# A four-layer graph attention network on one core: layer preparation by pairs of blocks, with statistics, row factors and first loads placed elsewhere

### Which function is being tuned?

```python
h = relu(layernorm(x)); x = x + L0(h, adj)   # 1 head of 256, no weights
h = relu(layernorm(x)); x = x + L1(h, adj)   # two attentions in a row, 4 heads of 64, elu
h = relu(layernorm(x)); x = x + L2(h, adj)   # 8 heads of 32, bias from pairs of curvatures
h = relu(layernorm(x)); x = x + L3(h, adj)   # 4 heads of 64, plus a projection of h

def attention(h, adj, W, a_i, a_j):          # the common form, per head
    v = h @ W
    e = leaky_relu(v @ a_i [:, None] + v @ a_j [None, :], 0.2)
    e = where(adj > 0, e, -big)              # L3: scores * adj, then nonzero ones
    return softmax(e, axis=1) @ v            # L2: softmax over axis 0 of the pairs
# L2 adds gate * sum_f wc[h, f] * |curv[i, f] - curv[j, f]| to e
# L3 adds bias, h @ proj_w.T and proj_b to the result
```

### Which lines change?

`prepare` is rewritten. It works on pairs of blocks, in straight code where it had loops on the engines; a PSUM tile holds the two transposes, and one copy takes both out.

- L0 has no product with the identity: the normalised rows go straight to `hs`, and TensorE computes only the two attention terms from the transposes.
- Row statistics (`bn_stats`) are taken in the attention phase that writes x, for all layers but the first, which takes them in four parts as x arrives.
- Sums of the values are taken inside the block loop and finished by eight accumulating matmuls. L2's curvature bounds and L3's bias are computed in the loop too.
- The first tile of row factors (and of raw terms in L3) is made in SBUF by TensorE: a column broadcast as the stationary operand times the identity, copied out by ScalarE. Later tiles are still loaded.
- The first ring of adjacency blocks is loaded in `prepare`. The phase no longer waits for values and row factors to land; `attend` waits, by quarters, on semaphores that outlive the phase.
- L2's values lose their column of ones (which nothing multiplied).

```diff
@@ prepare, sync and gpsimd
+            else:
+                for k in range(len(s_in)):
+                    sp.dma_start(adj[:, k, :], layer["adj_t"][k * P:(k + 1) * P, 0:IT]).then_inc(s_in[k], 16)
...
-                sp.dma_start(layer["aux"][part].rearrange("b p c -> p b c"), hs[:, part, :]).then_inc(s_out, 16)
+                sp.dma_start(layer["aux"][part].rearrange("b p c -> p b c"), hs[:, part, 0:CX]).then_inc(s_aux[k], 16)
...
-                sp.wait_ge(s_out, 16 + 16 * 4 + 32 * FK + 16 * nh)
-            else:
-                sp.wait_ge(s_out, 16 * 4 + 16 * (FK + first))
+                sp.wait_ge(s_out, 16 + 16 * FK + 16 * nh)
...
+                pool.dma_start(irow[k * FR:(k + 1) * FR, :], fit[0:FR, first + k, :]).then_inc(s_irow, 16)
@@ prepare, scalar
+            def normalise(b):
+                out = hs[:, b, 0:F] if plain else rows[:, b // 2 % 2, b % 2, :]
...
+            def keep_projected(k):
+                act.wait_ge(s_p, k + 1)
+                act.copy(hs[:, 2 * k:2 * k + 2, :], ps[:, 2 + 2 * (k % 2):4 + 2 * (k % 2), 0:C]).then_inc(s_hs, 1)
...
+            def keep_broadcast(target, first):
+                for h in range(nh):
+                    for c in range(BW):
+                        n = first + h * BW + c
+                        act.wait_ge(s_bc, n + 1)
+                        act.copy(target[:, 0, h, c * BANK:(c + 1) * BANK], ps[:, n % 8, :]).then_inc(s_be, 1)
@@ prepare, tensor
+                        if plain:
+                            b = 2 * k + e
+                            ins = pe.matmul(ps[:, 2, 2 * b:2 * b + 2], columns[c], wcat[:, c, :], start=c == 0, stop=c == KC - 1)
+                        else:
+                            ins = pe.matmul(ps[:, 2 + 2 * (k % 2) + e, 0:C], columns[c], wcat[:, c, :],
+                                            start=c == 0, stop=c == KC - 1)
...
+            def broadcast(columns, first):
...
+                            ins = pe.matmul(ps[:, n % 8, i * P:(i + 1) * P], columns[:, h, b:b + 1].broadcast_to([P, P]),
+                                            ident[:], start=True, stop=True)
...
+                for t in range(NB // 4):
+                    ins = pe.matmul(ps[:, 1, 0:F], ones[:], vparts[:, t, :], start=t == 0, stop=t == NB // 4 - 1)
@@ prepare, vector
+            for k in range(NQ):
+                copy_turned(k)
+                if fresh and k % 4 == 0 and k // 4 + 1 < PARTS:
+                    fresh_stats(k // 4 + 1)
+                if proj:
+                    dve.wait_ge(s_h, 2 * k + 2)
+                    xb = x[:, 2 * k:2 * k + 2, :]
+                    dve.tensor_tensor(xb, xb, pbias[:, 0, :].unsqueeze(1).broadcast_to([P, 2, F]), ALU.add).then_inc(s_bias, 1)
+                    if k > 0:
+                        add_projection(k - 1)
+                if mean and k % 2 == 0 and k >= 4:
+                    sum_values(k // 2 - 2)
+                if pair and k == 3:
+                    curvature_bounds()
+                if pair and k == 9:
+                    curvature_rows()
...
-                link(dve.tensor_tensor(x[:], x[:], pbias[:, 0, :].unsqueeze(1).broadcast_to([P, NB, F]), ALU.add))
...
-                    dve.tensor_reduce(vsum[:], vparts[:].rearrange("p b c -> p c b"), AX.X, ALU.add).then_inc(s_vs, 1)
@@ attend
+                if not (isinstance(it, int) and t == 0 and k < RING):
+                    sp.dma_start(adj[:, k % RING, :],
+                                 adj_t[bass.ds(j * P, P), bass.ds(it * IT, IT)]).then_inc(s_in[k % RING], 16)
...
+            for t in range(NT):
+                sp.wait_ge(s_aux[t], 16)
...
-            rows_in(0)
+            act.wait_ge(s_irow, layer["irow_dmas"] * 16)
...
+                if layer["stats"]:
+                    dve.wait_ge(s_out, it * TB + r + 1)
+                    for e in range(2):
+                        dve.bn_stats(keep["st"][:, it * IB + 2 * r + e, :], rows[:, e, :]).then_inc(s_st, 1)
@@ attend_pairwise
+            sp.wait_ge(layer["s_irow"], layer["irow_dmas"] * 16)
+            for k in range(4):
+                sp.wait_ge(layer["s_aux"][k], 16)
...
+                dve.wait_ge(s_xa, it + 1)
+                for b in range(IB2):
+                    dve.bn_stats(keep["st"][:, it * IB2 + b, :], xr[:, b, :]).then_inc(s_st, 1)
```

More of the change, by code:

```diff
@@ L65, in chained, with at_least @@
     return run
+def at_least(eng, sem, count):
+    if count > 0:
+        eng.wait_ge(sem, count)
 def prepare(nc, sem, ps, keep, layer):
     name, nh, d, src, norm = layer["name"], layer["nh"], layer["d"], layer["src"], layer["norm"]
-    C = F + 2 * nh
-    proj = layer.get("proj")
-    x, mean_v, ident, ones = keep["x"], keep["mean_v"], keep["ident"], keep["ones"]
+    proj, pair, nonzero, mean = layer.get("proj"), layer.get("pair"), layer.get("nonzero"), layer["mean"]
+    loads, fresh = layer.get("loads"), layer.get("fresh")
+    plain = nh == 1
+    x, mean_v, ident, ones, st = keep["x"], keep["mean_v"], keep["ident"], keep["ones"], keep["st"]
+    rowf, raw = layer["rowf"], layer.get("raw")
+    adj, s_in, s_aux, s_irow = layer.get("adj"), layer.get("s_in"), layer["s_aux"], layer["s_irow"]
+    width = IT2 if pair else IT
+    C = F + 2 * nh
+    CX = layer["cx"]
+    NQ = NB // 2
+    FK = max(1, nh * NB // P)
+    FR = min(P, nh * NB)
+    BW = width // BANK
     s_w, s_vec = sem("weights_in"), sem("vectors_in")
@@ L131, in prepare, with values @@
         rstd, shift = sm[:, 4, :], sm[:, 5, :]
-        REST = (NB - NB // 4) // 4
-        ranges = (slice(0, NB // 4), slice(NB // 4, NB))
-        fj_raw, fi_raw = ij[:, :, 0:nh], ij[:, :, nh:2 * nh]
+        PARTS = 4
+        BP = NB // PARTS
+        ranges = [slice(k * BP, (k + 1) * BP) for k in range(PARTS)] if fresh else [slice(0, NB)]
+        fj_raw, fi_raw = hs[:, :, F:F + nh], hs[:, :, F + nh:F + 2 * nh]
         knee, q, raw_fj = (keep["j_part"][:, k, :, 0:nh] for k in range(3))
+        def values(t):
+            return t[:, :, 0:F].rearrange("p b (h e) -> p b h e", e=d)
         block = ctx.enter_context(nc.Block())
@@ L201, in _ @@
                 pool.partition_all_reduce(cmax[:], cmax[:], P, RMAX).then_inc(s_cM, 1)
+            pool.wait_ge(s_pm, 1)
+            pool.partition_all_reduce(M[:], pm[:], P, RMAX).then_inc(s_M, 1)
+            irow = layer["irow"].rearrange("h (b n) -> (h b) n", n=P)
+            first = FK if nonzero else 0
+            if nonzero:
+                pool.wait_ge(s_fit, FK)
+                raw_row = layer["raw_row"].rearrange("h (b n) -> (h b) n", n=P)
+                for k in range(FK):
+                    pool.dma_start(raw_row[k * FR:(k + 1) * FR, :], fit[0:FR, k, :]).then_inc(s_irow, 16)
@@ L203, in _ @@
+            pool.wait_ge(s_fit, first + FK)
+            for k in range(FK):
+                pool.dma_start(irow[k * FR:(k + 1) * FR, :], fit[0:FR, first + k, :]).then_inc(s_irow, 16)
         @block.scalar
         def _(act):
-            def deviations(k):
+            def normalise(b):
+                out = hs[:, b, 0:F] if plain else rows[:, b // 2 % 2, b % 2, :]
                 if norm:
[L208 to L218, removed]
-                else:
[L220 to L231, removed]
@@ new lines, in _ @@
+            for k in range(NQ):
+                for b in (2 * k, 2 * k + 1):
+                    for n, part in enumerate(ranges):
+                        if norm and b == part.start:
+                            act.wait_ge(s_var, n + 1)
+                            act.activation(sm[:, 3, part], sm[:, 2, part], ACT.Sqrt).then_inc(s_std, 1)
+                            act.wait_ge(s_rstd, n + 1)
+                    if loads and not fresh and b % BP == 0:
+                        act.wait_ge(loads[b // BP], 16)
+                    if not plain and b % 2 == 0:
+                        at_least(act, s_t, k - 1)
+                    normalise(b)
+                if not plain and k > 0:
+                    keep_projected(k - 1)
@@ L246, in _ @@
-            act.activation(fi[:], fi[:], ACT.Exp, bias=top[:, 0:1]).then_inc(s_fi, 1)
+            act.activation(knee, shifted[:], ACT.Exp, bias=top[:, 0:1], scale=POS).then_inc(s_fac, 1)
+            keep_broadcast(rowf, nh * BW if nonzero else 0)
+            if mean:
+                act.wait_ge(s_vm, 1)
+                act.copy(mean_v[:], ps[:, 1, 0:F]).then_inc(s_mean, 1)
         @block.tensor
         def _(pe):
[L250 to L256, removed]
-                ins.then_inc(s_t, 1)
@@ L259, in turn, with turn_rows @@
[L259 to L264, removed]
-                    for c in range(KC):
-                        ins = pe.matmul(ps[:, 2 + k % 2, 0:C], turned[:, k % 2, c * P:(c + 1) * P], wcat[:, c, :],
-                                        start=c == 0, stop=c == KC - 1)
+            def turn_rows(k):
+                pe.wait_ge(s_h, 2 * k + 2)
+                at_least(pe, s_tc, k - 1)
+                for e in range(2):
```

(97 more changed lines are left out.)

403 lines of the change are left out of this document (166 added, 237 removed).

### What does the profiler show before the change?

The page is one execution under the profiler, slowest core; times in us unless marked ns, Lnnn a source line. Parts: engine busy times, 40 slices in busy tenths (PEclk is TensorE's granted clock), DMA queues, the critical chain, the costliest instruction groups (busy, mean ns, idle before and its releaser), DMA issues. The chain is left out here.

```text
span 6119.8 us, 106870 instructions
## 1 busy us (share of the span) xinstructions
PE 5555.2 (91%) x37779; PEld 3060.3 (50%) x37779; DVE 5141.5 (84%) x6665; ACT 3155.4 (52%) x5360; POOL 25.9 (0%) x50
## 2 busy tenths in 40 slices
PE   5998699998799995799999999999999998599897
PEld 3444222223122223677777777777777776122222
DVE  6767688886788885799999998999999996699997
ACT  2001211112011113677777777777777774588886
POOL 0000000000000000000000000000000000000000
PEclk8999899998899997899999999999999998799999
DMA  4663456552655654544444444444444442443433
GB/s 139 187 187 111 170 201 215 210 190 92 236 202 197 222 188 105 80 55 68 57 65 59 59 64 54 71 55 71 55 71 53 54 57 50 153 131 105 130 100 101
DMA packets 403816, 714.12 MB, mean 117 GB/s; under 512 B 35793, under 2 KB 311857, under 8 KB 395313
## 3 DMA queue, kind: packets, MB, share of 16 engines
q1 hardware_dynamic: 387674, 602.30, 42.2%
q0 software_dynamic: 5760, 71.31, 3.0%
q10 hardware_dynamic: 10176, 37.75, 1.8%
HBM read 609.56 MB, written 101.68 MB: 116 GB/s over the span
## 5 line engine op out<-in xcount | busy, mean ns | idle before, releaser
L1188 PEld LDWEIGHTS ps<-pair_coef,l_att_diff 121*128 121x128 f32 x16384 | 1854.4, 192 | 245.2 <-issue 244.1
L1188 PE MATMUL ps<-pair_coef,l_att_diff 121*128 121x128 f32 x16384 | 1903.7, 277 | 35.6 <-DMA l_att_diff<-krow 27.0
L1086 DVE SCALAR_TENSOR_TENSOR x<-l_att_rowf,j_part,x 128x512 f32<-128x512 f32 x2048 | 1379.6, 746 | 215.9 <-ACT x L1002 213.1
L1002 ACT ACTIVATE x<-ps 128x1024 f32<-128x1024 f32 x1024 | 1045.3, 1021 | 608.7 <-PE ps L1188 608.7
L992 ACT ACTIVATE l_att_diff<-pair_cj,pair_ci 96x256 f32 (+1 forms) x2560 | 1120.9, 497 | 0.0
L654 DVE SCALAR_TENSOR_TENSOR l1a_att_w<-l1a_att_rowf,j_part,l1a_att_adj 128x1024 f32<-128x1024 f32 x512 | 621.8, 1279 | 97.1 <-PE ps L748 51.6
L654 DVE SCALAR_TENSOR_TENSOR l1b_att_w<-l1b_att_rowf,j_part,l1b_att_adj 128x1024 f32<-128x1024 f32 x512 | 621.9, 1279 | 92.5 <-PE ps L748 49.6
L654 DVE SCALAR_TENSOR_TENSOR l_att_w<-l_att_rowf,j_part,l_att_edges 128x1024 f32<-128x1024 f32 x512 | 623.7, 1280 | 16.2 <-DVE l_att_edges L647 10.8
L770 PE MATMUL ps<-l_att_w,l_att_aux 128*64 128x512 f32 x2048 | 500.2, 613 | 118.9 <-DVE l_att_w L654 116.2
L558 ACT ACTIVATE l_att_edges<-l_att_raw,j_part 128x1024 int8<-128x1024 f32 x512 | 547.8, 1151 | 93.9 <-DVE l_att_w L654 93.9
L1096 DVE TENSOR_TENSOR l_att_wsum<-l_att_wsum,x 128x2048 f32<-128x2048 f32 x248 | 566.6, 2285 | 0.0
(11 more groups left out here) (237 smaller groups left out, 3597.6 us busy)
## 6 DMA issues: line engine op xcount, KB each, us to landing
l_att_adj<-adj_t_dram SPq DMA_DIRECT2D x256, 512.0 KB, 3.6
l1a_att_adj<-adj_t_dram SPq DMA_DIRECT2D x128, 512.0 KB, 3.9
l1b_att_adj<-adj_t_dram SPq DMA_DIRECT2D x128, 512.0 KB, 3.7
l_att_diff<-less SPq DMA_DIRECT2D x128, 512.0 KB
l_att_aux<-aux SPq DMA_DIRECT2D x256, 132.0 KB, 4.8
l1a_att_arows<-adj_dram SPq DMA_DIRECT2D x16, 2048.0 KB, 9.3
less<-l1a_att_arows POOLq DMA_DIRECT2D x16, 2048.0 KB, 8.0
l1b_att_arows<-adj_dram SPq DMA_DIRECT2D x16, 2048.0 KB, 9.1
```

Source lines behind the costliest of these rows:

```text
L1002: act.activation(w[:, k % 2, :, c * P:(c + 1) * P].rearrange("p h (g i) -> p g h i", i=R), ps[:, 2 * (c % 2):2 * (c % 2) + 2, :].rearrange ...
L1086: dve.scalar_tensor_tensor(rows, rowf[:, it % 2, h, :], knee[:, bass.ds(t * TJ + k, 1), h], rows, ALU.max, ALU.mult).then_inc(s_w, 1)
L1188: ins = pe.matmul(ps[:, 2 * (c % 2) + g // 4, col:col + P], diff[0:KM, e, c * CG + g, (k % 2) * P:(k % 2 + 1) * P], coef[:, it % 2, c * CG ...
```

### How long did it take before?

| what | value |
|---|---|
| time, median of 3 runs | 6120.36 us |
| profiled execution: its own time | 6121.42 us |
| profiled execution: span | 6119.8 us |
| TensorE matmul busy | 5555.2 us (91%) |
| VectorE busy | 5141.5 us (84%) |
| ScalarE busy | 3155.4 us (52%) |
| mean granted TensorE clock | 0.961 |

### What happened to the run time?

Run time went up by 0.53%.

The changed kernel takes 6148.33 us, the median of 5 runs (6143.29 to 6154.87), against 6117.89 us for the kernel before on the same chips (the median of 5 runs too, the three above among them). The ratio is 1.0053, with a 95% interval of 1.0038 to 1.0068: the kernel became slower by about 0.5%. The profiled execution, the longest of the five, has a span of 6153.2 us, 33.4 us more than the 6119.8 of before; the medians differ by 30.4 us.

The account below looks back on a forecast made before the run. TensorE was taken to bound the attentions, left alone, and chains of VectorE work, DRAM writes and loads the five preparations. Savings there of 104 us, less 8 for statistics, gave 6120 - 96 = 6024 us, range 5985 to 6060.

Parts of the forecast that it names:

- In L1 the tails are alike: L1's two preparations: tails like L0's, TensorE keeps its products; 25 us saved in the first half, 16 in the second.
- the 7 for L2: L2's preparation: only 7 us saved, since its start still waits for transfers of the bound rows and constants.
- the 30 for L3: L3's preparation: 30 us saved, the 8.69 us bias leaving the tail and broadcast read-backs of raw terms and row factors going.
- VectorE, with statistics and sums, then limits the loop: L0's block loop: without the identity product (1.04 us a block) VectorE sets the pace, for a saving of 11 us.
- 26 us, 11 in the loop and 15 in the tail: L0's preparation: 11 us saved by dropping the identity product, about 15 in the tail behind and around the scaling.
- a barrier and a load as 5 us: L0's tail: the 19.2 us from end of scaling to first weights shrink to an estimated 5 us.
- The sum of the values: L0's tail: some 4 us of sums move off the chain, part of the about 15 us.
- I gave them 8 us: Attentions: added statistics mostly hide under TensorE, with tails of a few us exposed, costing 8 us back.
- The reason I named for a slower kernel: L2's attention and preparations: statistics and straight code hold up TensorE, late values delay first tiles; 6140 us; slower: 0.02.
- Mostly hide under TensorE: Attentions: the statistics added there run mostly behind TensorE's work, leaving 8 us of cost in all.

### Why was the prediction wrong?

I forecast 6024 us, in a range of 5985 to 6060; it was 6148.33, slower than before instead of 96 us faster.

**Main cause.** The rewritten block loop puts ScalarE's copy of a product ahead of its normalising of the next pair, while TensorE transposes a pair before it multiplies the one before. In that order copy, normalise, transpose and multiply are a ring whose links hardly overlap: 4.11 us a pair where TensorE's own work is 2.6. The four loops with weights went from 220.4 us to 294.8. With that one copy moved a step later, the same kernel took 6046.72 us and its loops 190.4; with the opposite move made in the kernel before, that one rose from 6114.72 to 6387.28 (one run).

**The step that failed** is "In L1 the tails are alike, and TensorE keeps its products: 25 us for the first half, whose statistics leave the loop, and 16 for the second", and the same thought under the 7 for L2 and the 30 for L3. The loop was priced by what is taken out of it and by which engine is the busiest in it (in L0, "VectorE, with statistics and sums, then limits the loop"). No term of the sum stands for engines that wait for each other in turn. The diff had the answer in it: the order of calls on ScalarE and on TensorE, and how many pairs one may be ahead of the other. The loops were to be as long as before or shorter; they were 15.5, 16.0, 19.9 and 23.0 us longer. That is 74.4 us beyond no change, out of the 124 us between 6024 and 6148. Another 13.0 us were lost between the last weights of the four attentions and the first copies of transposes, where the forecast had nothing; 11.4 of them were gone again with the statistics taken in the preparations. Behind the last weights ahead of L2, for one, VectorE still takes four times 0.75 us of statistics, each between two pairs of rows that it finishes.

**L0.** I forecast 26 us, 11 in the loop and 15 in the tail. It was 14.8: about 5 in start and loop (the end of the loop came at 71.0 instead of 76.0 us) and 9.8 in the tail. L0 has no product to copy out, so no ring. But VectorE did not limit the loop, as the forecast had it: from 50 to 71 us of the trace TensorE was busy for 17.9 of 21 us and VectorE for 13.8, and VectorE waited up to 1.76 us for transposes. TensorE still loads the transposes as stationary operands to form two columns, 1.71 us a pair, and its transposes took 1.09 us a pair where the same ones took 0.65 in L1's loop at full clock. By these durations it ran at the lower clock all through L0's loop, and the forecast had no term for its work there once the identity was gone.

**The tails.** I counted a barrier and a load as 5 us behind the scaling. It was 11.0 in L0 (86.27 to 97.25). Most of it is that the phase ends only when GpSimd's write of the row factors has landed: it was issued 0.5 us behind the scaling and took 6.9 us to land, and the first load followed 1.4 us later. With that write on SyncE the stretch from the last copy to the first load fell from 5.43 to 1.31 us in L0 and from 4.39 to 1.28 in L1. The sum of the values was not off the path altogether either: with the write on SyncE, the first load followed the copy of the mean, which came 4.3 us behind the scaling (86.25 to 90.56). Still, the tails were the part that went well: from the end of the block loop to the first weights the five preparations were 59 us shorter, 12.4 and 12.7 of it in L1, where I had put most of 41 us.

**L2 and L3.** In L2, as forecast, the start waits for transfers whatever the statistics do: VectorE is idle for 15.73 us before and 19.44 after until the gate has landed. Counted from L1's last weights the loop begins 3.4 us later than before. Curvature work of 9.3 us (2420.05 to 2429.30) now stands in the loop ahead of a copy of transposes, and even with ScalarE's copy moved a step later L2's loop took 47.5 us where L1's took 38.6 and 38.8. In L3 the bias of 8.69 us left the tail; with it and with the read-back of two broadcasts the tail lost 19.6 us, and the loop, in which the bias now stands, took 23.0 back.

**The statistics.** I gave them 8 us. With the statistics taken in the preparations again the kernel took 6123.27 us, 25 less than with them in the attentions. L2's attention alone is 9.9 us longer with them and L0's 7.1. The reason I named for a slower kernel was this one, with 6140 us; it was close in number and in part in mechanism, but it is the smaller part of the loss, and I gave it 2 in 100. "Mostly hide under TensorE" rests on shares over a whole attention (VectorE busy for 337 of 465 us and for 2376 of 2600); where one row tile ends and the next begins, VectorE works without a break, and in L0 0.75 us of statistics for two blocks stand there ahead of the next weights.

**The other terms.** With the ring opened, so with ScalarE's copy a step later, the kernel stands at 6046.72 us. That lies in the range that I gave, but on its chip the kernel before took 6114.72, so the gain was 68 us where I had forecast 96. Term by term, in the spans of the two traces, the stretches without attention got shorter by 14.5 us ahead of L0 (forecast 26), by 24.6 and 18.1 in L1 (25 and 16), by 9.7 in L2 (7) and by 20.3 in L3 (30), and the attentions got longer by 9.8 (8). L1, L2 and the price of the statistics come out near the forecast, L0 and L3 do not. That L1 agrees is partly luck. Its tails saved 12.4 and 12.7 us, less than the 16 for the second half, and its loops became 14.3 and 6.1 us shorter than before, where the forecast had some 9 us for the statistics of the first half (25 less 16) and nothing for the second. The term that was not looked at, the ring, decided the sign.

### What carries over to other kernels?

When a software pipeline is rewritten, write down for each engine the order of its steps and follow one item through all queues: the period is the longest ring of "waits for" through program order, not the busiest engine's work. How far each in-order engine runs ahead is as much part of the change as the instructions themselves; here one call moved by one step was worth about 100 us of 6148. Work that is moved onto an engine because "it has room" is to be checked where one tile ends and the next begins, since that engine may be the one that all wait for there, and not against the mean of the stage.

### What did the runs show of the hardware?

In these runs the busy share of TensorE didn't tell the clock that it was granted. The changed kernel in L1's first preparation, in windows from the start of its loop:

```profile
598.00:604.00 6.00, 4.32 (x13) 2.96 (x12) 0.69 (x1) 1.59 (x3) 0.00 (x0) 0.50 0.02 9
604.00:610.00 6.00, 4.32 (x12) 2.96 (x11) 0.69 (x1) 1.59 (x3) 0.00 (x0) 0.50 0.00 0
610.00:616.00 6.00, 4.32 (x18) 3.33 (x17) 0.77 (x2) 1.59 (x3) 0.00 (x0) 0.77 0.00 0
616.00:661.00 45.00, 26.56 (x133) 19.90 (x132) 18.32 (x17) 17.45 (x33) 0.00 (x0) 1.00 0.00 0
```

It is granted 0.50 (1.2 GHz) for the first 12 us of the loop, with TensorE busy for 4.32 of every 6 us, 0.77 on the mean of the next 6, and then 1.00 (2.4 GHz) for 45 us, with a busy share of only 59%. In the kernel before with the ring put in, the clock stayed at 0.50 for 106 us of the loop at a busy share of 68%, with gaps of 1.1 to 1.2 us in each step. Ahead of the changed kernel's loop TensorE had been idle for 13.18 us before its first transposes and for 4.34 us before the second ones. With the ring opened the clock was at full within the first 6 us of the loop (0.56 on the mean of them, 1.00 after). The Trainium skill says in "TensorE: Matmul & The Clock Gate", Part 1, that the clock starts in the throttled state and that activity releases it. The traces agree for the start of the loops with weights (0.50 in the changed kernel's L1, 0.56 and then 1.00 with the ring opened); that a loop which is busy for two thirds of the time may stay at 1.2 GHz for 106 us, while another at 59% keeps 2.4 GHz, is what these runs add.

The clock column needs a check against durations at the start of a trace. It gives 1.00 all through L0's preparation in the changed kernel, yet four transposes there take 1.09 us, as they do in L1 while the column says 0.50 (1.09 to 1.12), and 0.65 where it says 1.00:

```profile
63.99 1.09 PE L276 MATMUL ps<-ident,l_hs 128*128 128x128 f32 x4
...
64.88 1.71 PE L290 MATMUL ps<-l_wcat,l_turned 128*128 128x2 f32 x8
```

In the kernel before, L0's product of 258 columns took 1.04 us and a block's two transposes 0.38 to 0.44, as at full clock. With the identity's product gone, L0's loop thus ran its transposes at 1.2 GHz, by their durations. That the missing product is the cause is not shown: in the kernel before with the ring put in, L0 still had its product of 258 columns, and there too a block's transposes took 0.69 us and the product 1.93, as at the lower clock, while the column read 1.00 from 24 to 134 us.

In this kernel the next phase did not begin before a transfer issued by GpSimd had landed; with the same transfer on SyncE it began 3.1 us (L1's first half) and 4.1 us (L0) sooner behind the last copy. The Trainium skill tells in "DMA: Bandwidth & Descriptors", section SWDGE vs HWDGE vs iDMA, that GpSimd's transfers have their descriptors made in software and SyncE's in hardware, which is faster to set up. No run here shows the set-up by itself, and landing was no faster (7.5 us on SyncE, 5.7 on GpSimd in L1's first half); what differed was that the phase waited. Whether that wait is of the hardware or is put there by how the program is built, these runs don't tell.
